# Masked attention over strips of heads: one row-grouped stretch per macro, four score banks and three unit banks

**Profile.** How to read it: one execution, slowest core, us unless ns; L and a number is a source line. 1 busy time by engine, 2 the same in 40 slices (tenths; PEclk the granted TensorE clock), 3 DMA queues, 4 the chain that set the end, 5 groups by cost and what they waited for, 6 DMA issues and landing times.

```text
span 60.1 us, 1814 instructions
## 1 busy us (share of the span) xinstructions
PE 50.7 (84%) x707; PEld 33.9 (56%) x707; DVE 32.9 (55%) x121; ACT 30.0 (50%) x59; POOL 28.2 (47%) x33
## 2 busy tenths in 40 slices
PE   2999798999999959999999999999999999544100
PEld 0326534339669526787797787778657777332000
DVE  3205449558057942566665864864810067579930
ACT  0275408155943991465596792851842895011010
POOL 4500000000199999999976999787397000000000
PEclk9999999999999999999999999999999999999655
DMA  0699689970000000000000000000000000000131
GB/s 0 125 329 360 150 290 392 373 227 26 0 11 0 5 0 0 0 11 0 0 0 0 11 5 0 0 11 0 0 0 11 0 0 0 0 0 0 40 101 45
DMA packets 3736, 3.79 MB, mean 63 GB/s; under 512 B 272, under 2 KB 3088, under 8 KB 3728
## 3 DMA queue, kind: packets, MB, share of 16 engines
q1 hardware_dynamic: 3152, 3.02, 15.7%
q10 hardware_dynamic: 576, 0.66, 4.1%
HBM read 3.41 MB, written 0.26 MB: 61 GB/s over the span
## 4 chain that ended last, share of the span: by engine, by line
PE 69%; DVE 8%; DMA 7%; POOL 5%; issue 4%; ACT 3%; ACTq 0%; POOLq 0%
PE ps_s L523 15%; PE ps_u L487 15%; PE ps_o L541 12%; DMA kin_sb<-kin 7%; POOL probs L228 5%; PE ps_s L512 4%; PE ps_u L496 4%; PE ps_s L475 3%; PE ps_s L478 3%; PE ps_u L523 2%; ACT probs L268 2%; DVE stats L432 2%; PE ps_s L576 2%; PE ps_s L541 2%; PE ps_u L512 2%
## 5 line engine op out<-in xcount | busy, mean ns | idle before, releaser
L372 DVE CUSTOM_DVE_ANT_0 masked<-ps_u,mask_max 128x512 bf16<-128x512 f32 x32 | 21.3, 687 | 11.9 <-PE ps_u L487 9.2
L228 POOL TENSOR_TENSOR probs<-probs,adj_t_sb 128x512 int32<-128x512 int32 x19 | 23.8, 1279 | 3.2 <-ACT probs L268 3.0
L268 ACT ACTIVATE probs<-ps_s 128x512 f32<-128x512 f32 x28 | 15.2, 596 | 11.7 <-PE ps_s L523 11.7
L487 PE MATMUL ps_u<-k_sb,q_sb 32*128 32x512 f32 x64 | 17.1, 635 | 0.6 <-ACT q_sb L280 0.4
L523 PE MATMUL ps_s<-qs,k_sb 32*128 32x128 f32 x224 | 16.2, 282 | 0.0
L523 PEld LDWEIGHTS ps_s<-qs,k_sb 32*128 32x128 f32 x224 | 13.8, 186 | 2.1 <-issue 0.7
L541 PE MATMUL ps_o<-probs,v_ones 128*32 128x128 f32 x224 | 8.7, 276 | 0.8 <-POOL probs L228 0.8
L219 POOL TENSOR_TENSOR v_ones<-v_sb,bv_sb 128x512 f32<-128x512 f32 x1 | 1.3, 1277 | 14.0 <-ACT v_sb L297 14.0
L487 PEld LDWEIGHTS ps_u<-k_sb,q_sb 32*128 32x128 f32 x64 | 4.9, 183 | 4.1 <-issue 2.7
L541 PEld LDWEIGHTS ps_o<-probs,v_ones 128*32 128x32 f32 x224 | 5.9, 109 | 1.8 <-issue 1.2
L469 PE MATMUL ps_u<-zeros 128*128 128x512 bf16 x8 | 3.6, 631 | 1.2 <-DVE zeros L331 1.2
(11 more groups left out here) (74 smaller groups left out, 47.1 us busy)
## 6 DMA issues: line engine op xcount, KB each, us to landing
adj_sb<-adj SPq DMA_DIRECT2D x4, 256.0 KB, 8.4
adj_t_sb<-adj_t SPq DMA_DIRECT2D x2, 512.0 KB, 8.7
kin_sb<-kin ACTq DMA_DIRECT2D x1, 322.0 KB, 4.1
x_sb<-x SPq DMA_DIRECT2D x1, 256.0 KB, 8.3
qin_sb<-qin SPq DMA_DIRECT2D x1, 193.0 KB, 3.9
qin_sb<-qin ACTq DMA_DIRECT2D x1, 192.0 KB, 5.0
vin_sb<-vin SPq DMA_DIRECT2D x1, 128.0 KB, 4.6
out<-y_sb SPq DMA_DIRECT2D x1, 128.0 KB, 1.9
```

The lines of the kernel that those rows point to most:

```text
L228: nc.gpsimd.tensor_tensor(p, p, adj_t_sb[:, :, tile(m // 2)], ALU.mult).then_inc(pool_masked, 1)
L268: nc.scalar.activation(probs[:, m, g, :, :], score_bank(m, g)[:].rearrange("p (t b) -> p t b", t=NT), ACT.Exp, scale=SCALE).then_inc(exped, 1)
L372: nc.vector.tensor_tensor_reduce(masked[:, g, :], ps_u[g][:], mask_max[:, m // 2, :], 1.0, FLOOR, ALU.add, ALU.max, peak[:, m % 2, at:at + ...
L487: nc.tensor.matmul(ps_u[g][:], q_sb[strip(g), q, tile(i)], k_sb[strip(g), q, :], start=True, stop=True).then_inc(unit_scored[g], 1)
```

**Timings so far.**

| what | value |
|---|---|
| time, median of 2 runs | 62.24 us (62.07 to 62.42) |
| profiled execution's own time | 62.21 us |
| its span in the profile | 60.1 us |
| mean granted TensorE clock | 0.966 |
| PE busy | 50.7 us (84%) |
| DVE busy | 32.9 us (55%) |
| ACT busy | 30.0 us (50%) |
| POOL busy | 28.2 us (47%) |
| share of PE in the chain that ended last | 69% |

**Computes.**

```python
msg = h_neigh[None, :, :] + E[edge_types]          # edge_types is adj itself
q = (x @ Wq.T + bq).reshape(Bt, H, DH)
k = (msg @ Wk.T + bk).reshape(Bt, Bn, H, DH)
v = (msg @ Wv.T + bv).reshape(Bt, Bn, H, DH)
scores = einsum('bhd,bnhd->bhn', q, k) / sqrt(DH)
scores = where(adj == 0, -1e9, scores)
attn = where(adj == 0, 0, softmax(scores))
out = einsum('bhn,bnhd->bhd', attn, v).reshape(Bt, d)
y = layernorm(x + out @ Wo.T + bo)                 # no gain, no offset
```

**Patch.** The four score banks now go by head, and the units have three banks in rotation (unit `QUAD * m + g` in bank modulo 3). In each turn of the loop two units come first, then all four heads' scores of macro p-2, then two units, then the whole values product of macro p-3, the turn of the peaks, and the mask products. The turned peaks lie in a part of the bank of the sums. The heads go in the order 2, 3, 0, 1, and GpSimd masks another choice of heads, 19 in all as before. The scores of macro 0 and the values of macro 4 come later. In the last part ScalarE copies the sums of macro 7 and the turned-back tiles, the banks of the three parts are others, and VectorE goes through them in another order. One more warming product is added.

```diff
-WARM = 8
+WARM = 9
-POOL_HEADS = [[0, 1, 2, 3], [1, 2, 3], [1, 2, 3], [1, 2, 3], [1, 2, 3], [1, 3], [1], []]
+HEADS = [2, 3, 0, 1]
+POOL_HEADS = [HEADS, [0, 1], [3, 0, 1], [0, 1], [3, 0, 1], [0, 1], [0, 1], [2]]
...
-        ps_u = [psum(f"ps_u{g}", [P, BN]) for g in range(QUAD)]
-        ps_s = [psum(f"ps_s{i}", [P, BN]) for i in range(3)]
+        ps_u = [psum(f"ps_u{i}", [P, BN]) for i in range(3)]
+        ps_s = [psum(f"ps_s{g}", [P, BN]) for g in range(QUAD)]
         ps_o = psum("ps_o", [P, 512])
+        o_turn = ps_o[:, P:2 * P]
...
+        def unit_bank(m, g):
+            return ps_u[(QUAD * m + g) % 3]
         def score_bank(m, g):
-            return ps_u[g] if m == LASTM else ps_s[(QUAD * m + g) % 3]
+            return {0: ps_u[0], 1: ps_u[2], 2: ps_s[2], 3: ps_u[1]}[g] if m == LASTM else ps_s[g]
         def sum_of(m):
-            return ps_s[0][:, 0:P] if m == LASTM - 1 else o_sum
+            return {LASTM - 2: ps_s[3], LASTM - 1: ps_s[0]}.get(m, ps_o)[:, 0:P]
...
             for m in range(MACROS):
                 unit_max(m, 0)
-                if m:
+                unit_max(m, 1)
+                if m in (1, 2, LASTM):
                     shift(m - 1)
-                unit_max(m, 1)
                 unit_max(m, 2)
-                if m == LASTM:
-                    shift_last(0)
+                if 2 < m < LASTM:
+                    shift(m - 1)
                 unit_max(m, 3)
-            shift_last(1)
+            shift(LASTM)
...
+            copy_o(LASTM - 3)
             copy_o(LASTM - 2)
             normalise(0)
-            copy_back(0)
             copy_o(LASTM - 1)
             normalise(1)
+            normalise(2)
             residual(0)
             moments(0)
-            copy_o(LASTM)
-            copy_back(1)
-            normalise(2)
             residual(1)
             moments(1)
-            copy_back(2)
+            residual(2)
+            moments(2)
             finish(0)
             finish(1)
-            residual(2)
-            moments(2)
             finish(2)
...
             def units(m, heads):
                 q, i = m % 2, m // 2
                 for g in heads:
-                    if m:
-                        pe.wait_ge(unit_maxed[g], m)
-                        if g == 3:
-                            pe.wait_ge(shifted, m)
+                    if m or g == 3:
+                        m_free, g_free = divmod(QUAD * m + g - 3, QUAD)
+                        pe.wait_ge(unit_maxed[g_free], m_free + 1)
...
-            units(0, range(QUAD))
+            units(0, [0, 1, 2])
             project_k(1, ps_s[0][:], slice(0, BN))
+            units(0, [3])
...
             for p in range(2, MACROS):
                 units(p, [0, 1])
                 if p == 2:
                     pe.wait_ge(v_copied, 1)
                 scores(p - 2, [2, 3])
-                turn_peaks(p - 1)
+                scores(p - 2, [0, 1])
+                units(p, [2, 3])
                 if p == 3:
                     pe.wait_ge(v_ready, 1)
                     pe.wait_ge(ones_ready, 1)
-                if p >= 3:
-                    values(p - 3, [0, 1])
-                mask_scores(p - 1, [0])
-                units(p, [2, 3])
-                scores(p - 1, [0, 1])
-                if p == LASTM:
-                    turn_peaks(LASTM, [0, 1])
-                if p >= 3:
-                    values(p - 3, [2, 3])
-                mask_scores(p - 1, [g for g in (2, 3) if not by_pool(p - 1, g)])
-            scores(LASTM - 1, [2, 3])
-            turn_peaks(LASTM, [2, 3])
-            mask_scores(LASTM, range(QUAD))
-            scores(LASTM, range(QUAD))
+                if 3 <= p < LASTM:
+                    values(p - 3)
+                turn_peaks(p - 1)
+                mask_scores(p - 1, HEADS)
+            scores(LASTM - 1, HEADS)
+            mask_scores(LASTM, [1, 0])
+            turn_peaks(LASTM)
+            mask_scores(LASTM, [3, 2])
+            scores(LASTM, HEADS)
+            values(LASTM - 3)
             values(LASTM - 2)
...
             turn_o(0)
             values(LASTM - 1)
-            turn_back(0)
             turn_o(1)
             values(LASTM)
+            turn_back(0)
+            turn_back(1)
+            turn_o(2)
             project(0)
-            turn_back(1)
-            pe.wait_ge(exped, QUAD * MACROS)
-            turn_o(2)
+            turn_back(2)
             project(1)
-            turn_back(2)
             project(2)
```

More of the change, by code:

```diff
@@ L67, in sem @@
             return ctx.enter_context(nc.semaphore(name))
-        ps_u = [psum(f"ps_u{g}", [P, BN]) for g in range(QUAD)]
-        ps_s = [psum(f"ps_s{i}", [P, BN]) for i in range(3)]
+        ps_u = [psum(f"ps_u{i}", [P, BN]) for i in range(3)]
+        ps_s = [psum(f"ps_s{g}", [P, BN]) for g in range(QUAD)]
         ps_o = psum("ps_o", [P, 512])
-        o_sum = ps_o[:, 0:P]
+        o_turn = ps_o[:, P:2 * P]
         kin_sb = sb("kin_sb", [P, KIN])
@@ L153, in tile @@
             return slice(P * i, P * (i + 1))
+        def unit_bank(m, g):
+            return ps_u[(QUAD * m + g) % 3]
         def score_bank(m, g):
-            return ps_u[g] if m == LASTM else ps_s[(QUAD * m + g) % 3]
-        def turned_peaks(m, pair):
-            return ps_u[3 if m < LASTM else 2 * pair][:, 0:P]
+            return {0: ps_u[0], 1: ps_u[2], 2: ps_s[2], 3: ps_u[1]}[g] if m == LASTM else ps_s[g]
         def sum_of(m):
-            return ps_s[0][:, 0:P] if m == LASTM - 1 else o_sum
-        turn_bank = [ps_s[1], ps_s[1], ps_u[0]]
-        back_bank = [ps_s[2][:, 0:2 * P], ps_s[2][:, 0:P], ps_u[1][:, 0:P]]
-        out_bank = [ps_s[2][:, 2 * P:4 * P], ps_s[2][:, 2 * P:3 * P], ps_u[2][:, 0:P]]
+            return {LASTM - 2: ps_s[3], LASTM - 1: ps_s[0]}.get(m, ps_o)[:, 0:P]
+        turn_place = [ps_s[1][:], ps_s[3][:, 2 * P:4 * P], ps_s[0][:, 2 * P:4 * P]]
+        back_place = [ps_s[1][:, 0:2 * P], ps_s[3][:, 0:P], ps_s[0][:, 0:P]]
+        out_place = [ps_s[1][:, 2 * P:4 * P], ps_s[3][:, P:2 * P], ps_s[0][:, P:2 * P]]
         def macros_of(part):
@@ L225, in mask_probs @@
                 pool.wait_ge(adj_t_in[m // 4], 16)
-                pool.wait_ge(exped, QUAD * m + g + 1)
+                pool.wait_ge(exped, QUAD * m + HEADS.index(g) + 1)
                 p = probs[:, m, g, :, :].bitcast(I32)
@@ L272, in copy_o @@
                 act.wait_ge(summed, m + 1)
+                if m < LASTM - 3:
+                    act.wait_ge(shifted, m + 3)
                 nc.scalar.activation(o_sb[:, m, :], sum_of(m), ACT.Identity, bias=guard[:]).then_inc(o_copied, 1)
@@ L284, in _ @@
             act.wait_ge(q_proj, 2)
-            nc.scalar.activation(q_sb[:, 1, 0:P], ps_s[2][:, P:2 * P], ACT.Identity,
+            nc.scalar.activation(q_sb[:, 1, 0:P], ps_s[3][:, 0:P], ACT.Identity,
                                  bias=q_bias(1)).then_inc(q_act, 1)
@@ L290, in _, with copy_back @@
             act.wait_ge(q_proj, 4)
-            nc.scalar.activation(q_sb[:, 1, P:BT], ps_s[1][:, 0:BT - P], ACT.Identity,
+            nc.scalar.activation(q_sb[:, 1, P:BT], ps_s[2][:, 0:BT - P], ACT.Identity,
                                  bias=q_bias(1)).then_inc(q_act, 1)
             mask_for_max(1)
-            exp(0, 0)
-            exp(0, 1)
             act.wait_ge(v_proj, 1)
-            nc.scalar.activation(v_sb[:], ps_s[2][:].rearrange("p (t d) -> p t d", t=NT), ACT.Copy).then_inc(v_copied, 1)
+            nc.scalar.activation(v_sb[:], ps_s[3][:].rearrange("p (t d) -> p t d", t=NT), ACT.Copy).then_inc(v_copied, 1)
             mask_for_scores(0)
+            mask_for_max(2)
             act.wait_ge(guard_ready, QUAD)
             for p in range(2, MACROS):
[L302 to L305, removed]
-                if p >= 3:
+                for g in HEADS:
+                    exp(p - 2, g)
+                if 3 <= p < LASTM:
                     copy_o(p - 3)
-                if p in (2, 4):
-                    mask_for_max(p // 2 + 1)
+                if p == 3:
+                    mask_for_max(3)
                 if p in (2, 4, 5):
                     mask_for_scores(1 if p == 2 else p - 2)
[L312 to L315, removed]
+            for m in (LASTM - 1, LASTM):
+                for g in HEADS:
+                    exp(m, g)
             act.wait_ge(eps_ready, 1)
             nc.scalar.activation(one[:], eps[:], ACT.Sqrt).then_inc(tables_loaded, 1)
+            copy_o(LASTM)
+            def copy_back(part):
+                act.wait_ge(back_turned, part + 1)
+                nc.scalar.activation(o_back[:, tiles_of(part), :], back_place[part].rearrange("p (i b) -> p i b", b=P),
+                                     ACT.Copy).then_inc(back_ready, 1)
             def deviation(part):
@@ L323, in deviation @@
                                      bias=eps[:]).then_inc(std_ready, 1)
-            deviation(0)
-            deviation(1)
-            deviation(2)
+            for part in range(len(PARTS)):
```

(98 more changed lines are left out.)

**Predicted.** The prediction took TensorE to bound the loop, with no idle time there. From 62.24 us it added 2.0 us for four longer turns and took off 1.5 us for the tail: 62.7 us, range 60.3 to 64.2 us.

**After the run.** The edit cost 1.1% of the run time.

| | before | after |
|---|---|---|
| time, median | 62.95 us (42 runs) | 62.98 us (43 runs) |
| ratio to before | 1 | 1.0107, 95% interval 1.0079 to 1.0134 |
| profiled execution's span | 60.1 us | 60.7 us |
| PE busy | 50.7 us | 52.9 us |
| POOL busy | 28.2 us | 28.2 us |

The kernel became about 1.1% slower, 0.7 us.

The account below looks back on a forecast made before the run.

Parts of the forecast that it names:

- The wait for the unit bank: Loop: a macro's fourth unit needs its first unit's bank, starts 2.05 us into the stretch and ends after 3.2 us.
- the release: Loop: after the first unit's 1.16 us and its maximum's 0.69 us, freeing its bank takes an estimated 0.2 us.
- The size of the loop's loss: Loop: a turn takes 4.8 us, 0.5 more than before; three turns with values and the last one pay 2.0 us.
- The last turn: End of the loop: it pays the same 0.5 us as the three turns that carry values.
- Before them I expect no difference: Before the turns that carry values: no difference, as the first values product waits for GpSimd's four macro 0 masks in both kernels.
- The tail: After the last values product: its copy, 1.8 us late on VectorE, starts at once on ScalarE, giving back 1.5 us.
- The rival: Loop: fourth unit's wait hides under scores, turn about 4.0 us, tail gain stays, 59.9 us; chance 0.27 for over 2% faster.

**Why the prediction was right in its total, with terms that were wrong and cancelled.**

**The main cause of the small loss.** The change saves 1.22 us behind the last values product and 0.19 us just ahead of it, and spends 0.98 us in three turns of the loop and 0.86 us before them. The main cause of both expenses is that the fourth unit (the product of query and keys of a macro's fourth head) has no PSUM bank of its own. With head 0's unit and maximum halved, so that its bank comes free early, the changed kernel went from 1.0107 to 0.9802 of the kernel before, while the same halving in the kernel before gave only 0.9971. With the fourth unit of macro 0 alone put into a free score bank, the part before the turns was 0.97 us shorter. About a quarter of the 0.98 us is not the bank: the turns p = 4 to 6 hold one mask product more than before, of about 0.26 us. That is read from the timelines; no run put the old choice of GpSimd's heads back.

**The wait for the unit bank: right.** The prediction had the fourth unit start 2.05 us into the stretch in which units and scores share the array, and the stretch end after 3.2 us. The trace has 1.91 and 2.96 us in one turn, and an end at 3.06 us in its neighbours. The difference is the release, estimated at 0.2 us with no row behind it and 0.06 us from the end of VectorE's read-out to the unit's start in the trace, and the unit itself, 1.05 us until the values product instead of 1.16. Issuing the third unit earlier changed nothing (51.53 against 51.54 us from first unit to last result), so it is the bank and not the order of issue that sets the length.

**The size of the loop's loss: twice what was measured.** Forecast were 0.5 us in each of four turns, 2.0 us in all. Three turns paid 0.98 us together (14.17 against 13.19 us, 0.33 us on average): the new turn, 4.8 us by forecast, took 4.72 us on average, and the old one 4.40 us instead of the 4.34 us of the one turn that was read (the three took 4.29, 4.34 and 4.56 us). The last turn was counted as one more of the same kind, but from the units of p = 7 to the end of the last values product the time fell by 0.19 us, from 12.65 to 12.46 us. The wait is there too: the stretch took 2.96 us, where the two stretches of before took 2.31 us. By the timelines it was offset by work that now lay elsewhere. Two mask products fewer stand in this part, about 0.5 us, and a turn-back was taken out from between the last values products; with the old order of the last parts put back this part took 0.22 us longer. The prediction asked for neither.

**"Before them I expect no difference": wrong, and this step failed.** The prediction saw that the first values product waits for GpSimd's masks of macro 0 in both kernels, and took that for the same time. It didn't ask when those masks can begin. They began at 19.51 us instead of 17.54, since the fourth unit of macro 0 runs alone for 1.05 us and the scores of macro 0 come later, and the product moved from 22.66 to 24.62 us. The turn p = 4 began 0.86 us later, counted from the first unit. With that one unit in a free score bank, everything from there on came 0.97 us earlier; with one of GpSimd's four masks of macro 0 left out, the idle wait of 0.74 us ahead of the product went, and the kernel's trace was 0.82 us shorter. An engine that both kernels wait for has to be followed back to its own start.

**The tail: right, a little too large.** Forecast 1.5 us, measured 1.22 us behind the last values product. The copy of the last sums starts 0.07 instead of 1.77 us behind it, but the turn-back of part 0 now stands there as well, ahead of its projection. With the old order of the last parts put back alone, the kernel took 1.0371 of the kernel before instead of 1.0107.

**The rival did not come about.** It had the fourth unit's wait hidden, a turn of about 4.0 us and a time of 59.9 us. (Four turns at 4.0 instead of 4.34 us and the tail's 1.5 us would give 59.4 us.) With head 0's units halved in the changed kernel, which takes the wait away, the turn took 4.17 us on average (12.52 / 3), 0.23 us less than the 4.40 of the kernel before. So the single stretch with four score banks and the undivided values product are a gain of about 0.2 us a turn, and its price, three unit banks for four units, is about 0.55 us a turn. This rests on a kernel with half of one head's unit left out; that four full units with a fourth bank would do the same was not tried, as all eight banks are taken.

**The total was right by luck as much as by the sum.** Forecast were 0.5 us more than before (62.24 to 62.7 us). Measured were 1.07% or 0.7 us by the ratio, and 0.43 us in the traces from the first unit to the last result. In the traces' terms the loop and what follows it up to the last values product were put 1.2 us too high (2.0 against 0.79), the part before them 0.9 us too low and the tail's gain 0.3 us too large, and these misses cancel to 0.1 us.

**What to carry to other kernels.**

When buffers are moved from one pool to another, time the loop of the pool that gets smaller: producer, consumer, release, producer again, from the start of the stretch. If that loop is longer than the work that can run beside it, the last producer stands alone; here that cost more than the freed wait was worth. And where two versions wait for the same engine, compare when that engine starts, not only whether it is waited for. In a ledger with several terms, look at a prologue, the loop and the tail each by itself: a total that fits can hide two terms that are wrong.

**What the runs showed of the hardware.**

**Products on different row strips start out of the order of the source.** In the kernel before, units stand ahead of scores, and each float32 unit has two passes. In its trace the units' first passes start at 32.13 us, the scores at 32.20 and the units' second passes at 32.67:

```profile
32.20 0.71 PE L523 MATMUL ps_s<-qs,k_sb 32*128 32x128 f32 x8
...
32.67 0.59 PE L487 MATMUL ps_u<-k_sb,q_sb 32*128 32x512 f32 x2
```

In this way the scores of two heads fill the time of the units of the two others. It has a limit: with the third unit behind 32 score passes in the source it started 1.42 us into the stretch (31.00 to 32.42 us in the changed kernel), and with it ahead of the last 16 of them 1.01 us into the same turn's stretch (31.99 to 33.00 us). Whether the compiler or the engine makes this order, the trace doesn't tell. The Trainium skill ("TensorEngine Tiling (Array Packing)", "Gotcha 1: PSUM Pressure") says that row tiling raises the pressure on PSUM, since different row tiles write to different banks. The trace agrees in this case: with four strips at work on units and scores, one bank less for the units made the stretches of a turn 0.42 us longer on average (9.08 against 7.83 us in three turns), although the scores had one more.

**The clock at the end.** In the changed kernel TensorE had a granted clock of 0.96 over the 9 us from 51 to 60 us; with the old order of the last parts it had 0.72 from 53 to 62 us, where it was busy for 2.83 us instead of 4.38. The last three slices of that trace (from 57.5 us) stood at 0.5, the 1.2 GHz level. The last projection there, from 57.40 us, took 0.80 us for two passes, against 0.41 us for two such passes at 55.69 us in the same trace:

```profile
PEclk9999999999999999999999999999999999998555
...
55.69 0.41 PE L618 MATMUL ps_s<-vin_sb,o_back 128*128 128x128 f32 x2
```

So about 0.4 us of the 1.34 us that the old tail costs goes with the lower clock, by this pair of products alone. With the new order the last projection is done earlier: with the fourth unit of macro 0 in a score bank the last three slices (from 54.8 us) stood at 0.5 too, but the projection had ended at 54.02 us, and the tail took the same 5.82 us as in the changed kernel.
